# A graph and mixture network on one core: the FFN of mix0's fourth layer moved beside the attention's nodes

## The diff under test

1. In layer 3 of mix0 all engines return after the linear attention. The FFN weights of that layer are not loaded there, and the 146 scatters of this layer become 62.
2. att_nodes gets that FFN as three generators (`tail_on_pe`, `tail_on_act`, `tail_on_dve`) in pieces. 26 pieces are run ahead of the loop over tiles (BEGUN), then 58 for every 100 tiles (PACE); ScalarE runs its piece four tiles later than TensorE (LEAD). The weights, biases and `hT` lie in XN, so XN's reload from `xn_tab` moves behind the last `fy`. `fy` shares PSUM banks with the scans' transposes.
3. In the loop of att_nodes the multiplication by the weights goes from POOL (one instruction per tile) to ScalarE (four Copy activations of 65 columns with a scale per partition). POOL only scatters there: 170 of them.
4. The carry across rows is done with 4 heads in 4 partitions: 4 instead of 10 transposes, 2 instead of 8 scans, 2 instead of 8 transposes back.
5. Scatters: project 40 to 46, att_rows one every 16 tiles (15, not 40), att_nodes 65 to 170, route 25 to 20, batch_norm the rest (28). EARLY 8 to 6.

```diff
-BESIDE = (20, 147, 145, 146)
+BESIDE = (20, 147, 145, 62)
+NODES = 170
-EARLY = 8
+EARLY = 6
...
# project
-                    self.place_pairs(pool, 40)
+                    self.place_pairs(pool, 46)
# att_rows
-                        if t % 6 == 5:
+                        if t % 16 == 15:
                             self.place_pairs(pool, 1)
# new functions
+    def tail_on_pe(self, pe):
+        GT, NG, GH, FC = self.GT, NT // self.GT, self.GT * P // 2, self.FC
+        pe.wait_ge(self.s_wf, 16 * 6)
+        for g in range(NG + 1):
+            for j in range(GT if g < NG else 0):
+                t = g * GT + j
+                pe.wait_ge(self.s_frow, t + 1)
+                need(pe, self.s_ftt, t - 1 if j else t)
+                pe.transpose(self.fpt[j % 2][:, 0, :], self.frow[:, j, 0:P], self.identf[:, :])
+                pe.transpose(self.fpt[j % 2][:, 1, :], self.frow[:, j, P:], self.identf[:, :]).then_inc(self.s_ftr, 1)
+                yield
+            need(pe, self.s_gel, g * (2 * FC))
+            for j in range(GT if g else 0):
+                t = (g - 1) * GT + j
+                need(pe, self.s_fh, t - 1 if j else t)
+                for f in range(FC):
+                    last = pe.matmul(self.fy[j % 2], self.fG[:, f, j * P:(j + 1) * P], self.fW2[:, f, :], start=f == 0, stop=f == FC - 1)
+                    if f == FC // 2 - 1:
+                        yield
+                last.then_inc(self.s_fy, 1)
+                yield
+            if g < NG:
+                pe.wait_ge(self.s_ftt, (g + 1) * GT)
+                for x in range(2 * FC):
+                    need(pe, self.s_gel, g * (2 * FC) + x - 1)
+                    for ch in range(2):
+                        last = pe.matmul(self.fu[x % 2], self.fW1[:, ch, x // 2 * P:(x // 2 + 1) * P], self.fhT[:, ch, x % 2 * GH:(x % 2 + 1) * GH],
+                                         start=ch == 0, stop=ch == 1)
+                    last.then_inc(self.s_u, 1)
+                    yield
...
# att_nodes
+        NR, PACE, LEAD = SW // ROW, 58, 4
+            BEGUN = (5, 9, 12, 15, 26)
+            more = lambda t: (t + 1) * PACE // 100 - t * PACE // 100
# att_nodes, sync: the FFN's weights first; XN is loaded at the end
-                    sp.dma_start(self.XN[:, :, :], self.xn_tab.rearrange("(t p) d -> p t d", p=P)).then_inc(s_xn, 16)
+                    w = lambda x: self.a["L0_mix_" + x][at(LAYERS - 1), :].squeeze(0)
+                    for first, size, x in ((0, 2, "ln2_g"), (2, 2, "ln2_b"), (4, 8, "b1")):
+                        sp.dma_start(self.fcols[:, first:first + size], w(x).rearrange("(c p) -> p c", p=P)).then_inc(self.s_wf, 16)
+                    sp.dma_start(self.fbrow, w("b2").partition_broadcast(P)).then_inc(self.s_wf, 16)
+                    sp.dma_start(self.fW1, ...).then_inc(self.s_wf, 16)
+                    sp.dma_start(self.fW2, ...).then_inc(self.s_wf, 16)
...
+                    sp.wait_ge(self.s_fy, NT)
+                    sp.dma_start(self.XN[:, :, :], self.xn_tab.rearrange("(t p) d -> p t d", p=P)).then_inc(s_xn, 16)
                     sp.wait_ge(s_xn, 16)
# att_nodes, gpsimd
-                    self.place_pairs(pool, 25)
-                    pool.wait_ge(s_w, 1)
-                    for t in range(RB):
-                        if t % 6 == 0:
-                            self.place_pairs(pool, 1)
...
-                        pool.tensor_tensor(x, x, W[:, t, :].unsqueeze(2).to_broadcast([P, HEADS, HD + 1]), ALU.mult).then_inc(s_sc, 1)
+                    self.place_pairs(pool, NODES)
# att_nodes, scalar
+                    for t in range(RB + LEAD):
+                        if t < RB:
+                            c = t // UB
+                            if t % UB == 0:
+                                act.wait_ge(s_ld[c % 2], c // 2 * 16 + 16)
+                            for h in range(HEADS):
+                                x = AR[:, c % 2, t % UB, h * (HD + 1):(h + 1) * (HD + 1)]
+                                last = act.activation(x, x, ACT.Copy, scale=W[:, t, h:h + 1])
+                            last.then_inc(s_sc, 1)
+                        for _ in range(more(t - LEAD) if t >= LEAD else 0):
+                            next(tail, None)
# att_nodes, vector and tensor, behind each tile's instruction
+                            for _ in range(more(t)):
+                                next(tail, None)
# mix0
-                            sp.wait_ge(s("cx"), NT)
-                            load_ffn(sp, "wf")
+                            if layer < LAYERS - 1:
+                                sp.wait_ge(s("cx"), NT)
+                                load_ffn(sp, "wf")
# mix0, vector, scalar and tensor, behind the attention
+                        if layer == LAYERS - 1:
+                            return
# route
-                    self.place_pairs(pool, 23)
+                    self.place_pairs(pool, 18)
```

More of the change, by code:

```diff
@@ L1011, in _, with tail_rows, tail_bias @@
                     steps(pe, RB, UB, 3, step)
+    def tail_rows(self, dve, g, j):
+        t = g * self.GT + j
+        need(dve, self.s_ftr, t - self.GT + 1)
+        dve.tensor_scalar(self.frow[:, j, :], self.RES[:, t, :], self.fmean[:, t:t + 1], self.frstd[:, t:t + 1], ALU.subtract, ALU.mult).then_inc(self.s_frow, 1)
+    def tail_bias(self, dve, g):
+        these = self.RES[:, g * self.GT:(g + 1) * self.GT, :]
+        dve.tensor_tensor(these, these, self.fbrow.unsqueeze(1).to_broadcast([P, self.GT, D]), ALU.add)
+        dve.drain()
@@ new lines, in tail_add, with tail_on_dve @@
+    def tail_add(self, dve, t):
+        dve.wait_ge(self.s_fy, t + 1)
+        dve.tensor_tensor(self.RES[:, t, :], self.RES[:, t, :], self.fy[t % self.GT % 2], ALU.add).then_inc(self.s_fh, 1)
+    def tail_on_dve(self, dve):
+        GT, NG = self.GT, NT // self.GT
+        for g in range(NG + 1):
+            for j in range(GT if g < NG else 0):
+                yield
+            for j in range(GT if g else 0):
+                if j:
+                    self.tail_add(dve, (g - 1) * GT + j - 1)
+                yield
+                yield
+            if g:
+                self.tail_add(dve, g * GT - 1)
+            for x in range(2 * self.FC if g < NG else 0):
+                if g + 1 < NG:
+                    if 2 <= x < 2 + GT:
+                        self.tail_rows(dve, g + 1, x - 2)
+                    if x == 2 + GT:
+                        dve.drain()
+                        self.tail_bias(dve, g + 1)
+                yield
@@ new lines, in tail_on_act @@
+    def tail_on_act(self, act):
+        GT, NG, GH = self.GT, NT // self.GT, self.GT * P // 2
+        for g in range(NG):
+            need(act, self.s_u, g * (2 * self.FC))
+            for j in range(GT):
+                act.wait_ge(self.s_ftr, g * GT + j + 1)
+                for ch in range(2):
+                    last = act.activation(self.fhT[:, ch, j * P:(j + 1) * P], self.fpt[j % 2][:, ch, :], ACT.Identity, scale=self.fcols[:, ch:ch + 1], bias=self.fcols[:, 2 + ch:3 + ch])
+                last.then_inc(self.s_ftt, 1)
+                yield
+            for _ in range(2 * GT if g else 0):
+                yield
+            need(act, self.s_fy, g * GT)
+            for x in range(2 * self.FC):
+                act.wait_ge(self.s_u, g * (2 * self.FC) + x + 1)
+                act.activation(self.fG[:, x // 2, x % 2 * GH:(x % 2 + 1) * GH], self.fu[x % 2], ACT.Gelu, bias=self.fcols[:, 4 + x // 2:5 + x // 2]).then_inc(self.s_gel, 1)
+                yield
@@ L1117, in _ @@
                     last.then_inc(s_dx, 1)
+                    for _ in range(BEGUN[4] - BEGUN[3]):
+                        next(tail, None)
                     dve.wait_ge(s_w, 1)
@@ L1144, in _, with begin @@
                     ident = self.identf
-                    pe.transpose(prow[:, 0:P], NDR[:, NR - 1:], ident[:, :])
-                    pe.transpose(prow[:, P:2 * P], NDR[:, 0:1], ident[:, :]).then_inc(s_ed, 1)
+                    tail = self.tail_on_pe(pe)
+                    def begin(k):
+                        for _ in range(BEGUN[k] - (BEGUN[k - 1] if k else 0)):
+                            next(tail)
+                    pe.transpose(prow[0:1, 0:P], NDR[:, NR - 1:], ident[:, :])
+                    pe.transpose(prow[0:1, P:2 * P], NDR[:, 0:1], ident[:, :]).then_inc(s_ed, 1)
                     pe.wait_ge(s_nb, 1)
@@ L1153, in _ @@
                         last.then_inc(s_mt, 1)
+                    begin(0)
+                    begin(1)
                     pe.wait_ge(s_run, 1)
[L1155 to L1156 removed]
+                    for j in range(4):
+                        last = pe.transpose(prow[:, j * P:(j + 1) * P], ends[:, j, :], ident[:, :])
                     last.then_inc(s_rt, 1)
+                    begin(2)
                     pe.wait_ge(s_rc, 1)
                     for s in range(2):
[L1160 to L1162 removed]
```

(6 more changed lines are left out.)

85 lines of the change are left out of this document (67 added, 18 removed).

## The program it belongs to

```python
xn = _layernorm(x)
x = x + _L0_gnn_ref(xn, edge_index, ...) + _L0_mix_ref(xn[None], ...)[0]
x = x + _L0_ffn_ref(_layernorm(x)[None], ...)[0]        # 16 experts, 2 of them for each node
xn = _layernorm(x)
x = x + _L1_gnn_ref(xn, src, dst, edge_weight, edge_weight_n2, ...) + _L1_mix_ref(xn[None], ...)[0]
x = x + _L1_ffn_ref(_layernorm(x)[None], ...)[0]        # the better half of the nodes of each block
```

## Where the time went without the edit

| | us |
|---|---|
| median of 3 runs | 6012.6 (6008.39 to 6014.05) |
| the profiled execution, its own time | 6014.89 |
| its span, first to last instruction | 6013.2 |
| busy: PE / DVE / ACT / POOL | 4404.6 / 3484.8 / 1799.8 / 3319.3 |
| mean granted TensorE clock | 0.859 |

### Its profile

How to read it: one execution, slowest core, us unless ns; L and a number is a source line. 1 busy time by engine, 2 the same in 40 slices (tenths; PEclk the granted TensorE clock), 3 DMA queues, 4 the chain that set the end, 5 groups by cost and what they waited for, 6 DMA issues and landing times. The chain is left out here.

```text
span 6013.2 us, 69323 instructions
## 1 busy us (share of the span) xinstructions
PE 4404.6 (73%) x20233; PEld 3115.7 (52%) x20233; DVE 3484.8 (58%) x6938; ACT 1799.8 (30%) x5528; POOL 3319.3 (55%) x2302
## 2 busy tenths in 40 slices
PE   3579779778787566666666466427975799998988
PEld 3347557456565344444444333224642677776456
DVE  8476574664733788888888667731125344443345
ACT  0133232332332366666666300001211122221122
POOL 0011488587687777777777677675555434441000
PEclk9989889989998788888788667658997899998999
DMA  6999421412312577777765233238983554544000
GB/s 222 311 356 358 104 21 2 103 7 26 78 2 29 143 226 214 216 209 209 197 195 142 56 86 100 62 86 258 313 245 93 212 207 185 208 188 146 1 26 22
DMA packets 776170, 881.41 MB, mean 147 GB/s; under 512 B 392349, under 2 KB 645312, under 8 KB 771496
## 3 DMA queue, kind: packets, MB, share of 16 engines
q1 hardware_dynamic: 348392, 633.65, 31.0%
q0 software_dynamic: 417328, 235.13, 19.0%
q10 hardware_dynamic: 10128, 8.79, 0.4%
HBM read 682.29 MB, written 240.09 MB: 153 GB/s over the span
## 5 line engine op out<-in xcount | busy, mean ns | idle before, releaser
L735 POOL DMA_INDIRECT pairs<-REC,FARC x800 | 1684.3, 2105 | 862.3 <-DMA pairs<-REC,FARC 542.7
L907 POOL DMA_INDIRECT a_KV<-kv_tab,KEYS x600 | 604.2, 1007 | 185.3 <-issue 171.3
L1009 PE MATMUL a_pa<-a_VW,identf 128*128 128x260 f32 x1920 | 648.1, 495 | 7.3 <-issue 3.9
L1009 PEld LDWEIGHTS a_pa<-a_VW,identf 128*128 128x128 f32 x1920 | 449.1, 246 | 104.9 <-ACT a_VW L971 4.5
L997 PE MATMUL a_pq<-QS,a_ohT 128*128 x720 | 156.0, 331 | 470.0 <-DVE a_otT L925 448.1
L2256 DVE TENSOR_TENSOR AIN<-AIN,w_pin 128x512 f32<-128x512 f32 (+1 forms) x325 | 216.4, 666 | 428.9 <-PE w_pin L2295 423.5
L971 ACT ACTIVATE a_VW<-a_KV,a_VW 128x64 f32<-128x64 f32 x1800 | 446.3, 335 | 4.9
L907 POOL DMA_INDIRECT XN<-kv_tab,KEYS x360 | 363.9, 1011 | 109.8 <-issue 103.4
L997 PEld LDWEIGHTS a_pq<-QS,a_ohT 128*128 128x128 bf16 x720 | 77.0, 107 | 572.3 <-issue 550.4
L1699 PE MATMUL m_bank<-m_QK,m_VX 128*128 128x320 f32 x1280 | 362.8, 443 | 3.6 <-ACT m_QK L1589 3.6
L1690 PE MATMUL m_bank<-m_VX,m_QK 128*128 128x256 f32 x1600 | 355.5, 383 | 2.5 <-ACT m_QK L1595 2.5
(11 more groups left out here) (578 smaller groups left out, 9359.1 us busy)
## 6 DMA issues: line engine op xcount, KB each, us to landing
pairs<-ZERO SPq DMA_DIRECT2D x32, 5000.0 KB, 39.2
e_W<-in_L_ffn_w SPq DMA_DIRECT2D x192, 512.0 KB, 5.7
REC<-pairs SPq DMA_DIRECT2D x100, 800.0 KB, 7.2
RES<-pairs SPq DMA_DIRECT2D x13, 3200.0 KB, 10.2
HB<-pairs SPq DMA_DIRECT2D x12, 3200.0 KB, 10.2
m_crow<-cell_tab SPq DMA_DIRECT2D x75, 488.3 KB
row_tab<-a_arow SPq DMA_DIRECT2D x240, 130.0 KB, 3.5
n_AR<-row_tab SPq DMA_DIRECT2D x30, 1040.0 KB, 5.2
```

Of the source, the lines that this page charges most:

```text
L735: pool.indirect_dma_start(self.pairs[half], bass.IndirectOffsetOnAxis(self.FARC[:, i:i + 1].bitcast(I32), 0), self.REC[:, i, 0:4].bitcast( ...
L907: pool.indirect_dma_start(KV[t % UB][:, j, :], None, self.kv_tab, bass.IndirectOffsetOnAxis(self.SIDX[:, t * ROW + j:t * ROW + j + 1], 0), ...
L1009: last = pe.matmul(sums[b], self.identf[:, :], VW[:, b, e, :, :], start=e == 0, stop=e == ROW - 1)
```

## On the chip

The kernel now needs 2.8% less time.

The changed kernel takes **5844.0 us** (median of 8 runs, 5833.2 to 5859.4) against 6013.3 for the kernel before beside it: a ratio of **0.9717**, 95% interval 0.9705 to 0.9728. The profiled spans are 6013.2 and 5847.3, so 165.9 us went, where 203 were forecast. The time lies in the range, 32 us above the forecast.

The account below looks back on a forecast made before the run. No single engine bounds the whole; each stage ends with whichever engine is last. Terms -7 - 198 + 14 - 58 + 48 - 2 = -203 took 6014.9 to 5812 us, range 5768 to 5895.

Parts of the forecast that it names:

- early fills: Layer 0: with EARLY 8 to 6, SP's end stays and layer 0 ends 7 us earlier (0 to 16.6).
- layer 3: Layer 3 of mix0: without its FFN 198 us go, and 62 scatters fit exactly.
- project and order_rows: project: six scatters more, with POOL already last and nothing to hide them, +14 us.
- att_rows: att_rows: POOL sets the pace, 25 scatters less save 58 us, new pace 5.40 a tile.
- after it: route and batch_norm: five scatters fewer, three more, 2 us less (12 less to 7 more).
- The scatters of att_nodes: att_nodes: 170 scatters take 436 us, AR loads costing 1.0 each, and end last, 48 us past the old end.
- The loop: att_nodes: TensorE leads at 1.28 a tile, 1.4 taken; the loop starts at 3465, lasts 336, ends at 3801.
- signs of being wrong: Loop's end behind the scatters by more than a few us, scatters at 2.7 and more, or layer 0 ending as before.
- Held-up tiles: Rival, att_nodes loop: pieces hold up the tiles, 1.9 a tile, +133, 5897 us; chance 0.15.
- half clock: Rival, att_nodes loop: TensorE's clock stays at 0.50, 2.43 a tile, +260, 6024 us; chance 0.03.
- VectorE holding back the scatters: Rival, att_nodes: each of 170 scatters waits for one VectorE instruction, +130, 5894 us; chance 0.05.
- VectorE in att_rows: Rival, att_rows: VectorE becomes the bound, only 26 of 58 us go, 5844 us; chance 0.07.

Follow-up runs that it names:

- nopieces: Changed kernel without the FFN's pieces in att_nodes, so the fourth layer's FFN is not computed: att_nodes 468 us, waits for landings 78.7 us.
- lead0: Changed kernel with LEAD 0 in place of 4: att_nodes 570 us, kernel 5987 us.
- noar: Changed kernel without att_nodes' 28 loads of AR after the first two, attention's sums not computed: att_nodes 419 us, waits for landings 19.8 us.
- best: Changed kernel with AR loads of one tile and scatters placed again (158 in att_nodes): 5773.9 us, ratio 0.9599 to the kernel before.
- ahead17: As the kernel with 158 scatters in att_nodes, but 152 there and 17 in place of 11 ahead in att_out: ratio 0.9597.

## Looking back

### Why the prediction was right or wrong

| term | forecast | measured |
|---|---|---|
| early fills | -7 | -1.2 (619.7 to 618.5) |
| layers 1 and 2 | 0 | 0.0 |
| layer 3 | -198 | -198.7 (1473.7 to 1890.9; 1472.5 to 1690.9) |
| project and order_rows | +14 | +12.8 |
| att_rows | -58 | -60.1 |
| att_nodes | +48 | +77.6 |
| after it | -2 | +3.7 |
| sum | -203 | -165.9 |

*Layer 3, project, att_rows* came out as worked. GpSimd's 62nd scatter ended at 1679.6, VectorE's last statistics at 1684.7, so 62 did fit, though the layer ended 5 us after it and not within the 2 that were named. In att_rows 15 scatters lie (3127.4 - 1918.4) / 14 = 86.36 us apart, 16 tiles of 5.40, the forecast's 5.26 + 2.34 / 16. VectorE did not become the bound. The 3.7 after att_nodes were not followed further.

*The scatters of att_nodes* are the main miss. That they would be last, and by far, was right; the size was not. The step that failed is "a single one is over in 5.2 us, not much longer than the two paces (4.7)": it set the load's own 5.2 against the 4.7 and left out that the scatter behind it still needs its own landing of 3.6. With both, 8.8 against 4.6, there is a wait of some 4 us in the worst case, and in the mean 2.1 for each load by the experiments, outside the bounds of 0 to 1.6, which came from one stretch of 5.2 MB loaded at once. 28 x (2.1 - 1.0) is 31 us, and the stage's excess is 30. That they agree so well is luck, as other terms were off and nearly cancel: the waits that stay without these loads were 19.8, not 8 (12 more); the bare pace was 2.31, not 2.35 (7 less); and the 38 scatters that waited lack their 0.3 us of idle time (11 less). The mean pace, (3613.6 - 3152.9) / 169 = 2.73, lies beyond the 2.7 that the prediction had named as a sign of being wrong; 2.55 was forecast. In the kernel before, scatters were so sparse in its loop that none waited for a landing, although landings there reached 5.9 us. That was a hint, but its trace did not show the price.

*The loop* was mis-sized the other way, and it made no difference: TensorE's floor was worked out as 1.28 and it ran at 1.27, not at 1.4, and began 55 us into the stage, not 65. It ended 103 us ahead of the last scatter (35 were forecast), and this is why nopieces, with a loop shorter still, saved nothing.

*The early fills.* "I leave SP's end where it is" failed. SP's end moved, from 609.5 to 615.1, past VectorE, which did end 14 us earlier (602.6 against 616.5). SP issues a fill when the one before has drained, and the drain was at its limit. The prediction's sentence "SP's fills go out as fast as their transfers drain" was right, and its own consequence was that later issue of two of them moves the end. The end "0 if SP ends later" is what happened. Layer 0 "ending as before" was named as a sign of error, and it showed. So two of the three signs of being wrong came, and the three larger errors (6 us here, 30 in att_nodes, 6 after it) all went one way; the time stayed in the range because layer 3, project and att_rows, the terms of most weight, held. The upper end of the forecast's own range adds up to 5868, not 5865; nothing rests on it.

*The rivals.* Held-up tiles and half clock did not come: the loop's 1.27 at 0.98. lead0 shows that the first would have been real without LEAD. VectorE holding back the scatters: a scatter's median is 2002 ns beside the loop and alone, and noar, with all of VectorE's one-hots, left 19.8 us of waits. The prediction's evidence against it was weak, as the rows of att_out hold no one-hot and only 27 instructions of that kind (tensor_scalar) among 161; the loop's own rows decide. The Trainium skill's rule that some VectorE instructions lock the port pair that GpSimd shares (SBUF — State Buffer, Who interferes with whom) would have made these scatters longer; no run here shows it for these instructions. VectorE in att_rows would have given the same 5844, but by a loss in another stage: a time alone does not tell which step was right.

### What to carry to other kernels

When work is moved beside other work, price the shared DMA engines by the *longest single transfer*, added to the latency of the small one that meets it, and compare that with the slack of what is in flight. This is an upper bound: for loads of 4 tiles it gives 3.6 + 3.8 = 7.4 us, and landings reached 5.6. Cutting the large transfers into pieces of one tile took the waits from 79.6 to 27.4 us at the same GB/s. When a stage ends at transfers that already fill the DMA engines (share 1.05), starting some of them later or earlier on the same queue moved the place of the wait here and hardly its end. And if the loop is not last, as nopieces shows, a better loop is worth nothing: first move what is last into other stages' gaps, here from 170 to 158 scatters, until the ends meet.

### What was not expected of the hardware

- A scatter lands in 3.5 to 3.7 us alone, and in up to 8.4 beside loads of 1.04 MB; beside the same bytes in loads of 130 KB in up to 5.3, and in noar's loop, without loads, in up to 5.1.
- What a load costs the scatters falls faster than its size: 2.1, 0.60, 0.21 and 0.03 us for loads of 1040, 520, 260 and 130 KB.
- From 185 to 600 the same fills went at 339 to 344 GB/s in the kernel before, the changed kernel, best and ahead17, and at 315 to 324 in the eight runs on the other two chips. There layer 1 started at 644 to 658, where the changed kernel had 618.5.
